# Row maxima of whole score tiles: two adjacent PSUM banks and one masked reduction, with two score banks

**Profiler page.** The page is one execution under the profiler, slowest core; times in us unless marked ns, Lnnn a source line. Parts: engine busy times, 40 slices in busy tenths (PEclk is TensorE's granted clock), DMA queues, the critical chain, the costliest instruction groups (busy, mean ns, idle before and its releaser), DMA issues. The chain is left out here.

```text
span 695.4 us, 17363 instructions
## 1 busy us (share of the span) xinstructions
PE 563.9 (81%) x5898; PEld 457.4 (66%) x5899; DVE 468.3 (67%) x1376; ACT 330.9 (48%) x725; POOL 382.3 (55%) x387
## 2 busy tenths in 40 slices
PE   1797989898998989999999989898999726029890
PEld 1445777777786877778786868777778715029780
DVE  7685868686868787777868687877876475104562
ACT  1443636454646556564646465565644324015550
POOL 8005657474767676555667676755559540531344
PEclk9778999999999999999999999999999965559996
DMA  4423223141404050513324050505120040563530
GB/s 113 91 61 88 64 65 82 40 93 37 100 18 106 20 117 0 125 27 91 67 59 102 16 125 1 117 1 124 36 73 3 25 123 2 217 175 120 178 122 13
DMA packets 36275, 52.83 MB, mean 76 GB/s; under 512 B 4193, under 2 KB 24196, under 8 KB 36241
## 3 DMA queue, kind: packets, MB, share of 16 engines
q1 hardware_dynamic: 34704, 49.21, 27.6%
q0 software_dynamic: 1536, 3.19, 1.3%
HBM read 12.66 MB, written 6.90 MB: 28 GB/s over the span
## 5 line engine op out<-in xcount | busy, mean ns | idle before, releaser
L348 POOL TENSOR_TENSOR probs_lo<-probs 128x1024 f16<-128x1024 f32 (+2 forms) x250 | 279.2, 1148 | 5.3
L529 ACT ACTIVATE probs<-banks 128x512 f32<-128x512 f32 (+3 forms) x384 | 171.4, 489 | 124.7 <-PE banks L605 120.6
L591 PE MATMUL banks<-K,T 128*128 128x512 f32 (+3 forms) x384 | 148.0, 424 | 31.5 <-DMA K<-K 28.7
L343 POOL TENSOR_SCALAR_AFFINE_SELECT probs<-probs 128x512 f32<-128x512 f32 x64 | 41.0, 641 | 210.9 <-ACT probs L529 210.9
L413 DVE CUSTOM_DVE_ANT_0 junk<-banks,mask_rows 128x512 bf16<-128x512 f32 (+3 forms) x256 | 119.9, 487 | 44.8 <-PE banks L591 42.3
L603 PE MATMUL banks<-T,K 128*128 128x512 f32 (+3 forms) x384 | 138.7, 369 | 0.8 <-ACT probs L529 0.5
L605 PE MATMUL banks<-T,K 128*128 128x512 f32 (+3 forms) x384 | 128.7, 346 | 0.0
L591 PEld LDWEIGHTS banks<-K,T 128*128 128x128 f32 x384 | 70.7, 197 | 78.8 <-DMA K<-K 22.3
L620 PE MATMUL banks<-v_hi,probs 128*128 128x65 bf16 x1152 | 113.1, 195 | 5.6 <-DVE probs_lo L486 3.4
L620 PEld LDWEIGHTS banks<-v_hi,probs 128*128 128x128 bf16 x1152 | 104.9, 98 | 14.9 <-issue 11.9
L622 PE MATMUL banks<-v_lo,probs 128*128 128x64 f16 x1152 | 112.5, 194 | 0.0
(11 more groups left out here) (133 smaller groups left out, 731.0 us busy)
## 6 DMA issues: line engine op xcount, KB each, us to landing
T<-q_lo SPq DMA_DIRECT2D x32, 256.0 KB, 3.8
T<-T SPq DMA_DIRECT2D x32, 256.0 KB, 4.9
K<-K SPq DMA_DIRECT2D x32, 256.0 KB, 4.4
w_now<-weights SPq DMA_DIRECT2D x24, 322.0 KB, 2.6
xs_rows<-blank SPq DMA_DIRECT2D x8, 390.0 KB, 2.8
W<-in_L_attn_W_qkv_dram SPq DMA_DIRECT2D x16, 192.0 KB, 4.3
weights<-in_L_ffn_W_dram SPq DMA_DIRECT2D x8, 256.0 KB, 2.7
aux<-xs_rows SPq DMA_DIRECT2D x1, 1584.0 KB, 8.1
```

Of the source, the lines that this page charges most:

```text
L348: pool.tensor_tensor(probs_lo[:, s, part], probs[:, s, part], probs_hi[:, s, part], ALU.subtract).then_inc(s_plo, 1)
L529: act.activation(probs[:, s, OFF[j] + c:OFF[j] + c + w], ps_s[:, n % RING_S, 0:w], ACT.Exp, scale=SCALE).then_inc(s_exp, 1)
L591: pe.matmul(ps_m[:, n % RING_M, 0:w], T1[:, b, s, P * i:P * i + P], K1[:, b, s, c:c + w], start=True, stop=True).then_inc(full["M"], 1)
```

**Timings so far.**

| what | value |
|---|---|
| time, median of 3 runs | 696.89 us (695.5 to 698.27) |
| profiled execution, span | 695.4 us |
| PE busy | 563.9 us (81%), 5898 matmuls |
| PEld busy | 457.4 us (66%) |
| DVE busy | 468.3 us (67%), 1376 instructions |
| ACT busy | 330.9 us (48%) |
| POOL busy | 382.3 us (55%) |
| L591 (maxima product), 512 wide and others, x384 | 148.0 us busy, idle before 31.5 us |
| L413 (masked maximum) x256 | 119.9 us busy |
| L416 (plain maximum) x128 | 87.8 us busy |

**Task.**

```python
# x: (2, 1024, 128); attention with 16 heads of 64; router bias, b1, b2 are not zero
x = x + layernorm(attention(layernorm(x)))     # causal, softmax over the masked scores, then @ W_out
x = x + layernorm(experts(layernorm(x)))       # top 1 of 8 experts, 128 -> 512 -> 128, relu, times the gate

# attention, per batch b and head h
score = q @ k.T / 8                            # 1024 x 1024
score = score * mask + 1e30 * (mask - 1)       # mask: lower triangle
out   = softmax(score) @ v                     # heads side by side, then @ W_out (1024 x 128)
```

**Patch.** A tile of score rows, up to 1,024 columns wide, is put into two adjacent banks by one or two matmuls, and one masked reduction over its whole width gives its maxima. There are 8 steps M0 to M7 in a stage instead of 12, from the widest tile to the narrowest. The maxima have two slots of two banks, the scores two banks instead of three. The merge of two half maxima is gone. The mask has 1,024 columns.

```diff
-    even = "M0 M1 M2 Q0 M3 M4 Q1 M5 S0 C0 S1 Q2 M6 S2 M7 S3 Q3 M8 S4 S5 O0 S6 M9 S7 S8 M10 S9 M11 O1 B0 R0 S10 S11"
-    odd = "M0 M1 T0 T1 M2 M3 Y0 M4 V0 M5 S0 S1 M6 V1 S2 M7 S3 S4 O0 S5 M8 M9 C0 S6 M10 Y1 S7 S8 M11 O1 S9 R0 S10 B0 S11"
+    even = "M0 M1 Q0 M2 Q1 M3 S0 C0 S1 Q2 M4 S2 S3 Q3 M5 S4 S5 O0 S6 S7 S8 M6 S9 M7 O1 B0 R0 S10 S11"
+    odd = "M0 M1 T0 T1 M2 Y0 V0 M3 S0 S1 M4 V1 S2 S3 S4 O0 S5 M5 C0 S6 M6 Y1 S7 S8 M7 O1 S9 R0 S10 B0 S11"
     words = (odd if r % 2 else even).split()
     return [(w[0], int(w[1:])) for w in words if w[0] not in gone]
-MAX_PIECES = [(i, c, min(512, P * (i + 1) - c)) for i in range(8) for c in range(0, P * (i + 1), 512)][::-1]
-NM = len(MAX_PIECES)
+MAX_TILES = list(range(8))[::-1]
+NM = len(MAX_TILES)
 SCORE_PIECES = [(j, c, min(512, P * (8 - j) - c)) for j in range(8) for c in range(0, P * (8 - j), 512)]
-RING_S = RING_M = 3
+RING_S = 2
+RING_M = 2
...
-        ps_s, ps_m, ps_r = banks[:, 0:RING_S], banks[:, RING_S:RING_S + RING_M], banks[:, RING_S + RING_M:]
+        ps_s, ps_r = banks[:, 0:RING_S], banks[:, RING_S + 2 * RING_M:]
+        ps_m = banks[:, RING_S:RING_S + 2 * RING_M].rearrange("p (n two) c -> p n (two c)", two=2)
-        mask_rows = sb("mask_rows", [P, 512])
+        mask_rows = sb("mask_rows", [P, L])

...
-        s_max_all = sem("s_max_all")

...
-            junk = sbm("junk", [P, RING_M, 512], BF16)
-            mx_half = sbm("mx_half", [P, 2, 2, IT])
+            junk = sbm("junk", [P, RING_M, L], BF16)

...
-                sp.wait_ge(s_const, 9)
+                sp.wait_ge(s_const, 8)

...
-                pool.memset(mx_half[:], -3.0e38).then_inc(s_const, 1)
-                pool.affine_select(out=mask_rows[:, 512 - P:], in_=mask_rows[:, 512 - P:], compare_op=ALU.is_ge, fill=NEG,
+                pool.affine_select(out=mask_rows[:, L - P:], in_=mask_rows[:, L - P:], compare_op=ALU.is_ge, fill=NEG,

...
-                dve.wait_ge(s_const, 9)
+                dve.wait_ge(s_const, 8)

...
                 def row_max(g, s, n):
-                    i, c, w = MAX_PIECES[n]
+                    i, slot = MAX_TILES[n], n % RING_M
+                    w = P * (i + 1)
                     dve.wait_ge(full["M"], NM * g + n + 1)
-                    dst = mx_half[:, s, c // 512, i:i + 1]
-                    if c + w == P * (i + 1):
-                        dve.sem_inc(s_carry_max, 1)
-                        dve.tensor_tensor_reduce(junk[:, n % RING_M, 0:w], ps_m[:, n % RING_M, 0:w], mask_rows[:, 512 - w:], 1.0,
-                                                 -3.0e38, ALU.add, ALU.max, dst).then_inc(s_max, 1)
-                    else:
-                        dve.tensor_reduce(dst, ps_m[:, n % RING_M, 0:w], AX_X, ALU.max).then_inc(s_max, 1)
-                    if n == NM - 1:
-                        dve.wait_ge(s_max, NM * g + NM)
-                        dve.tensor_tensor(mx[:, s, :], mx_half[:, s, 0, :], mx_half[:, s, 1, :], ALU.max
-                                          ).then_inc(s_max_all, 1)
+                    dve.sem_inc(s_carry_max, 1)
+                    dve.tensor_tensor_reduce(junk[:, slot, 0:w], ps_m[:, slot, 0:w], mask_rows[:, L - w:], 1.0,
+                                             -3.0e38, ALU.add, ALU.max, mx[:, s, i:i + 1]).then_inc(s_max, 1)

...
-                    i, c, w = MAX_PIECES[n]
-                    pe.matmul(ps_m[:, n % RING_M, 0:w], T1[:, b, s, P * i:P * i + P], K1[:, b, s, c:c + w],
-                              start=True, stop=True).then_inc(full["M"], 1)
+                    i, slot = MAX_TILES[n], n % RING_M
+                    for c in range(0, P * (i + 1), 512):
+                        w = min(512, P * (i + 1) - c)
+                        last = pe.matmul(ps_m[:, slot, c:c + w], T1[:, b, s, P * i:P * i + P], K1[:, b, s, c:c + w],
+                                         start=True, stop=True)
+                    last.then_inc(full["M"], 1)
                 def max_turned(g, s, bank):
-                    pe.wait_ge(s_max_all, g + 1)
+                    pe.wait_ge(s_max, NM * g + NM)
                     pe.transpose(ps_r[0:IT, bank, 0:P], mx[:, s, :], identf[:]).then_inc(full["R"], 1)

...
-                pe.wait_ge(s_const, 9)
+                pe.wait_ge(s_const, 8)

```

**Estimate beforehand.** TensorE, in order, was taken to set the end. From 696.9 us, 5 us were added for the lost score bank and 1 us taken off for the opening maxima: 700.9 us, between 688 and 711.

**Effect.** New time over old: 1.034, so slower.

| | before | after |
|---|---|---|
| time, median | 697.46 us (695.5 to 698.27) | 720.36 us (718.12 to 723.66) |
| ratio, 95% interval | | 1.034 (1.0304 to 1.0377) |
| profiled span | 695.4 us | 719.7 us |
| DVE busy | 468.3 us | 444.3 us |
| ACT busy | 330.9 us | 331.1 us |

The account below looks back on a forecast made before the run.

Parts of the forecast that it names:

- What bounds the kernel: Whole attention part: TensorE, working in order, sets the end and is busy nearly without a break from 150 to 350 us.
- one plain wait, for the copy of K: Maxima product held by the copy of K: TensorE's one plain idle time, 1.66 us in each pair of stages.
- The wait of S8: Even stages: score products meet the same wait for an exponential, but the 1.66 us for K behind it swallows it.
- VectorE's saving: Maxima on VectorE: wide reductions and no merge save some 1.06 us a stage, little on the path, counted as 0.
- as much maximum work stands ahead of the second Q residual: Even stages: Q copies start after the second Q residual, with as much maximum work ahead as before; counted as 0.
- The strongest rival: Even stages: VectorE's saved time reaches Q residuals and maxima bank releases, 0.5 us in 32 stages; 688 us, chance of faster 0.28.
- The 1 us expected from the opening maxima: Opening maxima of the kernel: the change was to gain 1 us there.
- The third score bank: Odd stages: the fifth score product waits for the third's exponential, about 0.45 us, 16 times: 7 us, part given back.
- the term of 5 us: Net cost counted for losing a score bank: 7 us of waits in odd stages, less what later waits give back.
- The maxima slots: Two-bank slots for maxima: the prediction had no term for a wait on when a slot comes free.

**Why the prediction missed.**

The prediction was 700.9 us, with 711 as the highest; the kernel took 720.4 us. M0 names the first product for maxima in a stage, S4 the fifth product for scores, and so on, as in the two lists of the diff.

**What bounds the kernel: right for even stages.** It was said that TensorE sets the end in order, with one plain wait, for the copy of K. The even stages bore that out: 16.80 us before and 16.87 after, because the first copy leaves 6.88 and 6.97 us after the stage's first product and the odd stage's M0 follows 9.9 us behind it in both. The wait of S8 there (S7 to S8 from 0.17 to 0.85 us) was swallowed, as forecast.

**VectorE's saving is off the path: right, its size was too large.** It was put at 1.06 us a stage; VectorE's busy time fell by 24.0 us in 32 stages, 0.75 us each. A 1,024-column maximum took 1,225 ns, close to the 1.23 us estimated, but each instruction overlaps the next by about 0.08 us. From start to start the two parts of a split tile took 0.61 us each, and the wide one takes 1.15 us, so 0.07 us is saved per tile and not 0.15. It was also said that as much maximum work stands ahead of the second Q residual as before; there is more (2,688 columns against 2,176), but the first copy leaves only 0.08 us later. With the pieces and the merge put back into the two-bank slots the kernel took 722.5 us against 720.4: the saving hardly shows. The strongest rival named, that the saving reaches the even stages and makes the kernel faster, falls by the same run. The 1 us expected from the opening maxima did not come either: M0 of stage 0 starts 40.5 us into the execution, where it was 39.8.

**The third score bank: right mechanism, mis-sized.** The prediction counted one wait, S4 for the exponential of S2, at 0.45 us in 16 stages, and took 2 of the 7 us off as given back. S3 to S4 did grow by 0.53 us, of which TensorE stood idle for 0.36. But in the same stage S9 comes right behind the long product O1, so S11 waits for the exponential of S9: 0.39 us more from S10 to S11. And where that wait stands at the end of the loop body, the next M0 follows S11 by 0.72 us and not by 0.17. Little was given back, 0.19 of 1.69 us in an odd stage. The step that failed is the term of 5 us: only the first of the places in an odd stage was found where two scores follow a third within the time of an exponential. It measured 11.8 us: with two score banks and nothing else changed, the kernel took 709.3 us, half of the loss, and the largest part that a run isolates. The odd stage grew from 14.93 to 16.01 us by it, out of 16.43.

**The maxima slots: not counted at all, and this took the time out of the range.** With the lost score bank alone the time would have stayed below 711 us; the other 11 us stood in the sum as nothing. The prediction summed VectorE's work and found as much of it ahead of the Q residual as before; it did not ask when a slot comes free. The first tile's maximum cannot begin before both of its products are done and then runs 1.23 us, so its slot is free 2.15 us after M0, where a one-bank piece was free after 1.38 us; M2 of an odd stage, two short steps later, waits (T1 to M2 from 0.36 to 0.80 us). That is 0.44 us in an odd stage, and 7 us in 16 of them by an estimate. With the 512-column tile first and nothing else changed, this wait was gone (0.36 us again) and the kernel took 716.0 us; the distances behind M2 grew instead (M2 to Y0 from 0.45 to 0.69 us), so that an odd stage gained 0.19 us only. Some 4 of the 11 us are not traced to a wait.

**Together.** With S9 ahead of O1, V1 between S3 and S4, and the small tile first, on the very banks and reductions of the change, the kernel took 698.5 us, 1.0037 times the kernel before (1.0012 to 1.0062). So the main cause of the 23 us is waiting for PSUM banks in odd stages, for exponentials first and for the first wide maximum second, in an order of steps that leaves too little work for TensorE between two uses of a bank. The two causes can't be split to the microsecond: the tile order gave back 4.4 us alone and 10.1 us on top of the moved steps. Why the stretch from stage 30 to the end of attention still takes 38.8 us with all these moves (before 36.7) was only seen, in the longer distances between the scores of the last stage, where no M and V steps stand between them (S1 to S2 0.91 us, before 0.46), and not tried.

The Trainium skill, Perfetto Trace Analysis, Identifying Performance Opportunities (Optimization Strategy), says that a gap which repeats on the engine that should be saturated can mean too few buffers for the next tile. This trace agrees: the 0.36 us idle before S4 and the 0.23 us before S11 come back in every odd stage from 8 to 23. The same page, Optimizing Tensor Performance (Matmuls), asks that independent products rotate through different banks; here all eight are in use in both kernels, and the order decided what eight banks are worth.

**What to carry to other kernels.**

When a ring of buffers is made smaller, walk the whole order of steps and compare, for each use, the work that stands between it and the use that must have been read out, with the reader's duration; the first wait found is seldom the only one. A buffer filled by two products and read by one instruction is free later than a single one (2.15 against 1.38 us here), even when the reader does less in all. Before such a layout is given up, move steps: putting long products between two uses of the scarce bank, and the narrow tile first, brought back 21 of 23 us here.

**What the runs showed of the hardware.**

A wait of TensorE at the end of a loop body costs more than itself. The branch record of TensorE's sequencer starts 1.17 us ahead of the next M0 in the kernel before, a full microsecond before S11 starts; in the kernel after it starts 0.60 to 0.65 us ahead of M0, some 0.1 us after S11 has been let go, and M0 comes 0.72 us after S11 where inside the body (r = 1) it comes 0.28 us after. With S9 moved, and S11 free to go, the distance was 0.17 us again.

Two maxima in a row on VectorE start 0.61 us apart although one takes 0.69 us and its read-out 0.08 (they start at 225.00 and 225.61 us in stage 11 of the kernel before): durations of neighbours overlap, so what a merged instruction saves is read from starts.
